# A three-layer feature-crossing network on one core: the lone chunk of layer 0 changes its arithmetic

### Which function is being tuned?

```python
x0 = xk = e
for idx, (W, b) in enumerate(params):          # three layers of 128 outputs
    z = jnp.einsum('bhd,bkd,hks->bsd', x0, xk, W) + b[None, :, None]
    z = jax.nn.relu(z)
    if idx != 2:
        half = z.shape[1] // 2
        xk = z[:, :half, :]
        direct.append(z[:, half:, :])
    else:
        direct.append(z)
logit = jnp.sum(jnp.concatenate(direct, axis=1), axis=-1)
h = jnp.concatenate([logit, dense_ctx], axis=1)
h = jnp.maximum(h @ W_top1 + b_top1, 0.0)
h = jnp.maximum(h @ W_top2 + b_top2, 0.0)
y = h @ W_top3
```

### What was edited?

Layer 0's lone chunk (chunk 6) becomes a kind of its own, "y". POOL still multiplies it, in the same place of its order. ScalarE now rounds the product to `y_hi` after the three groups of layer 0, VectorE makes `y_lo` = product - `y_hi` after the sum of layer 2's outputs, and TensorE takes the chunk as three FP32R matmuls, last in layer 0 instead of third of four. The first tile's layer 0 keeps the FP32 form. The chunk's weights are rounded and split once, ahead of the loop. The doubled half chunk is loaded by two transfers, one for each half of the partitions, in place of one with a repeating address. The weights of the final dense layers go into a part of `x0_pairs` that is no longer read, and their load is issued after layer 2 of tile 14 is read out, in place of at the head of the last tile.

```diff
-GROUPS = [[("s", 0, 2), ("s", 2, 2), ("p", 6, 1), ("s", 4, 2)],
+GROUPS = [[("s", 0, 2), ("s", 2, 2), ("s", 4, 2), ("y", 6, 1)],
...
+        wy_hi, wy_lo = (sb(f"wy_{part}", [P, LAYER], F32R) for part in ("hi", "lo"))
+        y_hi, y_lo = (sb(f"prod_y_{part}", [P, N], F32R) for part in ("hi", "lo"))
...
-        wt1_sb = sb("wt1_sb", [P, 2, H1])[:, :, :]
-        wt2_sb = sb("wt2_sb", [P, H1 // P, H2])[:, :, :]
+        spare = x0_pairs[:, TILES % 2]
+        wt1_sb = spare[:, 0:2, :]
+        wt2_sb = spare[:, 2:4, :].rearrange("p a (b n) -> p (a b) n", n=H2)
...
-                sp.dma_start(x0_pairs[:, parity, HALF_CHUNK, :],
-                             bass.AP(tensor=a.tensor,
-                                     offset=a.offset + (QUAD_ROW[q] + STEP * (HALF_CHUNK % QUAD)) * N,
-                                     ap=[[0, P // HALF], [N, HALF], [1, N]])
-                             ).then_inc(half_in[parity], 16)
+                for half in (slice(0, HALF), slice(HALF, P)):
+                    sp.dma_start(x0_pairs[half, parity, HALF_CHUNK, :],
+                                 bass.AP(tensor=a.tensor,
+                                         offset=a.offset + (QUAD_ROW[q] + STEP * (HALF_CHUNK % QUAD)) * N,
+                                         ap=[[N, HALF], [1, N]])
+                                 ).then_inc(half_in[parity], 16)
...
+            def round_y(t, p):
+                act.wait_ge(plain_ready, p + (PL[1] + 1))
+                nc.scalar.copy(y_hi[:, :], plain[:, plain_buffer(PL[1]), 0, :]).then_inc(y_rounded, 1)
...
-                act.wait_ge(split_used, used)
+                act.wait_ge(split_used if layer else plain_used, used)
...
-                if is_last(t):
-
-                    for out, source in ((wt1_sb, wt1[0:2 * P, :].rearrange("(c p) n -> p c n", p=P)),
...
                     if i == 2 and not (isinstance(t, int) and t == 0):
                         evacuate2(before, 1 - parity, s)
+                        if is_last(t):
+
+                            for out, source in ((wt1_sb, wt1[0:2 * P, :].rearrange("(c p) n -> p c n", p=P)),
...
                     for i in range(S[0]):
                         round_group(0, i, s, g + i, parity)
+                    round_y(t, at(act, t, P_TILE, PL[0]))
...
                     sum_over_d(1, direct2, t - 1 if isinstance(t, int) else dve.snap(t - 1),
                                acc_read[2], t, direct2_free)
+                if not is_last(t):
+
+                    dve.wait_ge(y_rounded, t + 1)
+                    nc.vector.tensor_tensor(y_lo[:, :], plain[:, plain_buffer(PL[1]), 0, :], y_hi[:, :].bitcast(F32),
+                                            ALU.subtract).then_inc(y_split, 1)
...
+                    elif kind == "y":
+
+                        pe.wait_ge(y_rounded, t + 1)
+                        for w in (wy_lo, wy_hi):
+                            nc.tensor.matmul(out, w[:, :], y_hi[:, :], start=False, stop=False)
+                        pe.wait_ge(y_split, t + 1)
+                        nc.tensor.matmul(out, wy_hi[:, :], y_lo[:, :], start=False, stop=True).then_inc(plain_used, 1)
```

More of the change, by code:

```diff
@@ L77, with of_kind @@
 WHOLE = [[(c, k) for what, c, k in groups if what == "d"] for groups in FIRST_GROUPS]
-def of_kind(kind, layer):
-    return [(c, k) for what, c, k in GROUPS[layer] if what == kind]
+def of_kind(kinds, layer):
+    return [(c, k) for what, c, k in GROUPS[layer] if what in kinds]
 S = [len(of_kind("s", layer)) for layer in range(3)]
-PL = [len(of_kind("p", layer)) for layer in range(3)]
+PL = [len(of_kind("py", layer)) for layer in range(3)]
 S_TILE, P_TILE = sum(S), sum(PL)
@@ L88 @@
 assert W[0] == S[0] and WHOLE[0] == of_kind("s", 0) and WHOLE[1] == of_kind("s", 1)[:W[1]]
-assert all([(c, k) for what, c, k in FIRST_GROUPS[layer] if what == kind] == of_kind(kind, layer)[skipped:]
-           for layer in range(2) for kind, skipped in (("s", W[layer]), ("p", 0)))
+assert all([(c, k) for what, c, k in FIRST_GROUPS[layer] if what in kinds] == of_kind(kinds, layer)[skipped:]
+           for layer in range(2) for kinds, skipped in (("s", W[layer]), ("py", 0)))
+assert of_kind("y", 0) == of_kind("py", 0) == [(CHUNKS0 - 1, 1)]
 S_START = -W[1]
@@ L208, in build @@
             sem("split_ready"), sem("hi_ready"), sem("lo_ready"), sem("split_used"))
+        y_rounded, y_split = sem("y_rounded"), sem("y_split")
         plain_ready, plain_used = sem("plain_ready"), sem("plain_used")
@@ L256, in build @@
         QUAD_INC = 16
+        HALF_INC = 32
         STORED_INC = 32
@@ L367, in multiply @@
             def multiply(layer, i, g, parity):
-                c, k = of_kind("p", layer)[i]
+                c, k = of_kind("py", layer)[i]
                 xk = x0_other if layer == 0 else xk_sb
@@ L383, in _ @@
             for i in range(PL[0]):
-                pool.wait_ge(quad_in[0][of_kind("p", 0)[i][0] // QUAD], QUAD_INC)
+                pool.wait_ge(quad_in[0][of_kind("py", 0)[i][0] // QUAD], QUAD_INC)
                 multiply(0, i, i - PL[0], 0)
@@ L406, in tile @@
                     if layer == 1:
-                        pool.wait_ge(quad_in[parity][of_kind("p", 1)[i][0] // QUAD], quads)
+                        pool.wait_ge(quad_in[parity][of_kind("py", 1)[i][0] // QUAD], quads)
                     if layer == 0 and not i:
@@ L410, in tile @@
                     if layer == 0:
-                        pool.wait_ge(quad_in[1 - parity][of_kind("p", 0)[i][0] // QUAD], next_quads)
+                        pool.wait_ge(quad_in[1 - parity][of_kind("py", 0)[i][0] // QUAD], next_quads)
                     if carries and n == P_TILE - 1:
@@ L445, in round_weights @@
             def round_weights(layer):
-                for i, (c, k) in enumerate(of_kind("p", layer) if layer else ()):
+                for i, (c, k) in enumerate(of_kind("py", layer) if layer else ()):
                     nc.scalar.copy(w_plain[layer][:, i, 0:k, :], w_sb[layer][:, c:c + k, :])
@@ L450, in round_weights @@
                     last = nc.scalar.copy(w_hi[layer][:, i, 0:k, :], w_sb[layer][:, c:c + k, :])
+                if layer == 0:
+                    last = nc.scalar.copy(wy_hi[:, :], w_plain[0][:, 0, 0, :])
                 if layer:
@@ L538, in tile @@
                 before = (t - 1) if isinstance(t, int) else act.snap(t - 1)
-                if is_last(t):
-                    for out, source in ((wt1_sb, wt1[0:2 * P, :].rearrange("(c p) n -> p c n", p=P)),
-                                        (wt2_sb, wt2.rearrange("(c p) n -> p c n", p=P)),
-                                        (wt3_sb[:, :], wt3), (bt2_sb[:, :], bt2)):
-                        load(out, source, mlp_loaded)
                 for i in range(W[1] if isinstance(t, int) and t == 0 else 0, S[1]):
@@ L548, in tile @@
                         evacuate2(before, 1 - parity, s)
+                        if is_last(t):
+                            for out, source in ((wt1_sb, wt1[0:2 * P, :].rearrange("(c p) n -> p c n", p=P)),
+                                                (wt2_sb, wt2.rearrange("(c p) n -> p c n", p=P)),
+                                                (wt3_sb[:, :], wt3), (bt2_sb[:, :], bt2)):
+                                load(out, source, mlp_loaded)
                     if i == 3 and not is_last(t):
@@ L580, in tile @@
                         evacuate(0, t + 1 if isinstance(t, int) else act.snap(t + 1), 1 - parity,
-                                 s + (S[1] + S[0]))
+                                 at(act, t, P_TILE, PL[0]) + (PL[1] + PL[0]))
             all_tiles(act, tile)
@@ L614, in _ @@
             dve.wait_ge(w0_loaded, 32)
-            for kind in "ps":
+            for kind in "ys":
                 for i, (c, k) in enumerate(of_kind(kind, 0)):
-                    out = w_plain[0][:, i, 0:k, :] if kind == "p" else w_sb[0][:, c:c + k, :]
+                    out = w_plain[0][:, i, 0:k, :] if kind == "y" else w_sb[0][:, c:c + k, :]
                     last = nc.vector.tensor_tensor(out, w_sb[0][:, c:c + k, :], w0m_sb[:, c:c + k, :], ALU.add)
@@ L629, in split_weights @@
                                                    w_hi[layer][:, i, 0:whole_chunks, :].bitcast(F32), ALU.subtract)
+                if layer == 0:
+                    last = nc.vector.tensor_tensor(wy_lo[:, :], w_plain[0][:, 0, 0, :], wy_hi[:, :].bitcast(F32),
+                                                   ALU.subtract)
                 if layer:
@@ L694, in tile @@
                 quads = at(dve, half, QUAD_INC, QUAD_INC)
+                halves = at(dve, half, HALF_INC, HALF_INC)
                 next_quads = at(dve, half, QUAD_INC, QUAD_INC * (1 + parity))
@@ L702, in multiply1 @@
                     if i == S[1] - 1:
-                        dve.wait_ge(half_in[parity], quads)
+                        dve.wait_ge(half_in[parity], halves)
                     multiply(1, i, s, i, parity)
@@ L772, in _, with contract @@
```

(6 more changed lines are left out.)

### Where does the old version spend its time?

One profiled execution on the slowest core, in us unless ns is written; L12 is line 12 of the kernel. 1 busy time (PEld: TensorE's weight loads), 2 busy tenths in 40 slices (PEclk: granted clock), 3 DMA queues, 4 the chain that ended last, 5 costly groups with the idle time before them and its releaser, 6 DMA issues.

```text
span 621.9 us, 7339 instructions
## 1 busy us (share of the span) xinstructions
PE 603.4 (97%) x2010; PEld 378.7 (61%) x2010; DVE 544.3 (88%) x507; ACT 351.6 (57%) x447; POOL 516.5 (83%) x324
## 2 busy tenths in 40 slices
PE   4897999999999999999999999999999999999998
PEld 1554566666666666666766666666666666666553
DVE  1567998989899998989899998989899998989652
ACT  4335647465565657566665657556665657556323
POOL 6695989989898999989898998989898999739160
PEclk9999999999999999999999999999999999999999
DMA  9769462817354471917345371916445281802000
GB/s 225 241 204 331 159 240 50 325 40 286 99 181 178 122 260 41 330 42 264 121 159 199 99 281 36 332 48 243 138 156 206 78 298 35 317 37 69 0 0 0
DMA packets 75276, 100.63 MB, mean 162 GB/s; under 512 B 15841, under 2 KB 30689, under 8 KB 75266
## 3 DMA queue, kind: packets, MB, share of 16 engines
q1 hardware_dynamic: 65568, 94.57, 43.7%
q10 hardware_dynamic: 4578, 4.66, 2.7%
q0 software_dynamic: 5120, 1.29, 1.6%
HBM read 94.10 MB, written 6.39 MB: 162 GB/s over the span
## 4 chain that ended last, share of the span: by engine, by line
PE 89%; DMA 4%; POOL 3%; issue 2%; ACT 1%; DVE 1%; SPq 0%; ACTq 0%; DVEq 0%
PE acc L794 41%; PE acc L804 30%; PE acc L809 16%; POOL gathered L362 3%; DMA x_scratch<-gathered 2%; PE split L879 1%; DMA gathered<-tables,rows_now 1%; DMA x_pairs<-x_scratch 1%; PE split L816 1%; ACT xk_sb L482 0%; DVE split L641 0%; DMA ids_sb<-ids 0%; ACT prod_hi L477 0%; PE xk_ps L884 0%; ACT xk_ps L482 0%
## 5 line engine op out<-in xcount | busy, mean ns | idle before, releaser
L371 POOL TENSOR_TENSOR plain<-x_pairs,xk_sb 128x1024 f32<-128x1024 f32 x144 | 341.6, 2399 | 37.3 <-ACT xk_sb L482 36.4
L477 ACT CAST prod_hi<-split 128x1024 fp32r<-128x1024 f32 x219 | 222.0, 1015 | 188.2 <-DVE split L641 178.6
L794 PE MATMUL acc<-plain,w_plain 128*128 128x512 f32 x608 | 284.2, 592 | 0.0
L650 DVE TENSOR_TENSOR prod_lo<-split,prod_hi 128x1024 fp32r<-128x1024 f32 x219 | 262.3, 1222 | 14.0 <-ACT prod_hi L477 13.7
L641 DVE TENSOR_TENSOR split<-x_pairs,xk_ps 128x1024 f32<-128x1024 f32 x219 | 257.8, 1222 | 18.9 <-ACT xk_ps L482 15.6
L804 PE MATMUL acc<-prod_hi,w_lo 128*128 128x512 f32 x438 | 230.1, 525 | 3.6 <-ACT prod_hi L477 3.6
L362 POOL DMA_INDIRECT gathered<-tables,rows_now x160 | 154.1, 963 | 39.3 <-issue 34.1
L794 PEld LDWEIGHTS acc<-plain,w_plain 128*128 128x128 f32 x608 | 114.8, 189 | 88.9 <-issue 77.1
L804 PE MATMUL acc<-prod_hi,w_hi 128*128 128x512 f32 x406 | 159.8, 394 | 0.0
L809 PE MATMUL acc<-prod_lo,w_hi 128*128 128x512 f32 x438 | 136.1, 392 | 2.0 <-DVE prod_lo L650 1.9
L804 PEld LDWEIGHTS acc<-prod_hi,w_lo 128*128 128x128 f32 x438 | 82.6, 188 | 51.9 <-issue 37.7
(11 more groups left out here) (43 smaller groups left out, 92.2 us busy)
## 6 DMA issues: line engine op xcount, KB each, us to landing
x_pairs<-x_scratch SPq DMA_DIRECT2D x62, 1024.0 KB, 6.9
x_pairs<-x_scratch SPq DMA_DIRECT2D x16, 768.0 KB, 8.9
x_scratch<-gathered SPq DMA_DIRECT2D x16, 360.0 KB, 2.8
x_pairs<-x_scratch SPq DMA_DIRECT2D x16, 256.0 KB
gathered<-tables,rows_now POOLq DMA_INDIRECT x160, 5.8
x_other<-x_scratch SPq DMA_DIRECT2D x32, 80.0 KB
x_pairs<-x_scratch SPq DMA_DIRECT2D x4, 512.0 KB, 5.5
x_other<-x_scratch SPq DMA_DIRECT2D x16, 96.0 KB
```

The costliest lines, as they stand in the source:

```text
L371: nc.gpsimd.tensor_tensor(plain[:, plain_buffer(g), 0:k, :], x0_pairs[:, parity, c:c + k, :], over_chunks(xk[:, parity, :], k), ALU.mult). ...
L477: nc.scalar.copy(prod_hi[:, buf, 0:k, :], split[:, psum_buffer(g), 0:k, :]).then_inc(hi_ready, 1)
L650: nc.vector.tensor_tensor(prod_lo[:, buf, 0:k, :], split[:, psum_buffer(g), 0:k, :], prod_hi[:, buf, 0:k, :].bitcast(F32), ALU.subtract).t ...
L794: last = nc.tensor.matmul(out, w_plain[layer][:, g, j, :], plain[:, slot, j, :], start=start, stop=(n == len(groups) - 1 and j == k - 1))
```

### How long did it take before?

| | before |
|---|---|
| median of 3 runs | 624.49 us (623.96 to 625.51) |
| the profiled execution's own time | 624.09 us |
| its span in the trace | 621.9 us |
| TensorE matmul busy | 603.4 us, 97% |
| VectorE busy | 544.3 us, 88% |
| ScalarE busy | 351.6 us, 57% |
| POOL busy | 516.5 us, 83% |
| the granted TensorE clock, mean | 1.00 |
| the chain that ended last | TensorE 89%, DMA 4%, POOL 3%, issue 2% |

### Did it help?

Run time went down by 0.65%.

| | before | after |
|---|---|---|
| median | 624.93 us (4 runs, 623.96 to 625.51) | 620.92 us (4 runs, 619.77 to 621.36) |
| ratio after/before | | 0.9935, 95% interval 0.992 to 0.995 |
| the profiled execution's own time | 624.09 us | 621.36 us |
| its span | 621.9 us | 619.2 us |
| VectorE busy | 544.3 us | 553.7 us |

What follows compares the result with a forecast made beforehand. The prediction took TensorE to bound the steady tile, busy for all of 35.30 us. The lone chunk's 15 x 0.17 = 2.5 us was the only gain: 624.5 - 2.5 = 622.0 us, between 620.8 and 624.8.

Steps and rivals of the forecast that it cites:

- adds an issue on SyncE, off the path: Half chunk's load: splitting it into two transfers adds an issue on SyncE, off the path; no time credited.
- The prediction's main term: Layer 0's lone chunk on TensorE: three FP32R matmuls, 0.69 us, replace two FP32 passes, about 0.86 us; 0.17 us less.
- the waits of 1.61 and 1.11 us: ScalarE's rounding, about 0.6 us, fits its 1.61 us wait; VectorE's subtraction, about 0.65, its 1.11, shortened to 0.94.
- The rival: VectorE's subtraction waits out one 0.94 us POOL gather per tile; 14 tiles of 0.47 us, 631 us; chance of slower 0.11.
- The later load of the final layers' weights: End of kernel: these weights load some 8 us later but still land before their use.
- 15 x 0.17: The 15 loop tiles preparing a next layer 0 each save 0.17 us, wholly on TensorE's path: 2.5 us.

### Why the prediction's time held, and which of its steps failed

**Main cause.** The change does two independent things that each make the kernel faster, and the larger is one that the prediction gave no time: the store of tile 1's gathered rows no longer waits for a slow transfer that runs on two of the 16 DMA engines. The half chunk's two transfers alone took the kernel from 625.09 to 622.06 us (ratio 0.9955, 0.9941 to 0.997). The new treatment of the lone chunk alone (its product split in two, three FP32R matmuls in place of the FP32 one, the half chunk still loaded by one transfer) took it to 623.96 us (0.9975, 0.9966 to 0.9985). Together they measured 4.0 us: 624.93 to 620.92.

**The half chunk's load.** The prediction said that splitting this load into two transfers "adds an issue on SyncE, off the path". That step failed. The one transfer with a repeating address ran at about 51 GB/s and a DMA share of 0.13 (40 to 42 us), where other loads reached 380 GB/s. In the head, the store of tile 1's gathered rows was queued behind it: 80 of its 640 packets of 576 bytes moved only from 42.4 to 44.0 us, when the slow transfer had ended, and the other 560 were through by 39.4. So tile 1's first load was issued at 44.64 us, against 42.38 after the change. At the end of that chain VectorE waited 3.11 us for `x_pairs` before, and 1.68 after:

```profile
51.19 1.23 DVE L641 TENSOR_TENSOR split<-x_pairs,xk_ps 128x1024 f32<-128x1024 f32 x1 [3.11 <-DMA x_pairs<-x_scratch]
```

```profile
49.14 1.23 DVE L666 TENSOR_TENSOR split<-x_pairs,xk_ps 128x1024 f32<-128x1024 f32 x1 [1.68 <-DMA x_pairs<-x_scratch]
```

With the single transfer kept but issued behind that store, for tile 0 alone, the kernel took 622.35 us against 625.04 (ratio 0.9952, 0.9932 to 0.9971): as much, within the intervals, without any second transfer. That the old transfer used two engines is read from its packets: from 39 to 42 us those of 2048 bytes take together 2.0 to 2.1 us in each microsecond. The trace does not name the engine of a packet. The Trainium skill, page "DMA: Bandwidth & Descriptors", section "Rules for kernel authors", says that an outermost dimension of few copies, such as a leading zero stride, confines a transfer to at most that number of engines. By that rule the old transfer used two of 16 at most; the share of 0.13 over the slow stretch (2/16 = 0.125) agrees.

**Why only in the head.** In the loop the same slow transfer runs ahead of nothing urgent: with the two transfers alone the period stayed at 35.20 us. Before the change the trace shows a stretch at 51 GB/s and a share of 0.17 from 124 to 128 us as well, and TensorE is busy all through it.

**TensorE's time for the lone chunk.** The prediction's main term, 0.86 - 0.69 = 0.17 us for each tile, had the mechanism right and was a little short: the period went from 35.20 to 35.00 us. The chunk itself takes the forecast 0.69 us. (The prediction read a spacing of 0.24 us off two rows and then reckoned with 0.23; measured are 0.22 to 0.24, 0.23 in the mean.) The missing 0.03 us is found in its neighbours, in one tile of each profile: the layer's other 18 FP32R matmuls took 4.10 us after (303.13 to 307.23, all in one row), and 4.14 before (12 from 304.22 to 306.97, and six behind the FP32 chunk, which stood 0.232 us apart). With the FP32 matmul put back and everything else kept, the period was 35.20 again, and with the FP32 chunk of the kernel before merely moved to the last place it was 35.20 too: the arithmetic is the cause, not the order.

**The added work is hidden in the steady loop, but not in the first tile.** The prediction placed the rounding and the subtraction in the waits of 1.61 and 1.11 us, with 0.3 left; measured they took 0.62 and 0.68 us, and in the steady tile VectorE still waited 0.30 us. The rival, that the subtraction would wait out a gather, did not come true: it takes 0.68 us in the 14 tiles where POOL gathers beside it and in the one where it does not. The Trainium skill, page "SBUF — State Buffer", section "Who interferes with whom", says that a VectorE instruction with two SBUF inputs contends with a GpSimd instruction that reads SBUF, not with one that only writes it; that the gathers cost it nothing here agrees with that only if descriptor writing counts as the latter, which no run here separates. The later load of the final layers' weights cost nothing either, as forecast: from VectorE's last sum of outputs to the end of the span are 15.0 us before and after.

**What the step "15 x 0.17" left out.** The forecast multiplied 0.17 us by the 15 layers that take the new form, 2.5 us, and so took all 15 as gain and nothing as price. The new treatment alone saved 14 x 0.20 = 2.8 us in the period, and the device time fell by 0.9 to 2.1. Two things are given back, both ahead of 130 us. In the first tile TensorE waits for VectorE anyway, and there the subtraction stands in VectorE's row without a gap: from one pair of VectorE's products (54.64 us before, 52.59 after) to the next (59.28, 57.77) are 5.18 us in place of 4.64, so 0.5 us. And in the profiles of the changed kernel and of the new treatment alone TensorE's granted clock falls to 0.50 (1.2 GHz) for 3.4 us, from 62.3 us in the one and 65.9 in the other. Shortly before, in 2 us (59 to 61, and 64 to 66), TensorE was busy for 0.09 us in the one and 0.77 in the other. From the first to the second of the rows that sum the outputs, the changed kernel took 26.28 us and the new treatment alone 26.00, against 24.76 before, and 24.76 also with all of the new work but an FP32 matmul, in whose profile the clock did not fall. That puts the price of the fall at 1.2 to 1.5 us in a run that has it. Windows of the new treatment alone (columns: us, then busy time and instructions of TensorE, its weight loads, VectorE, ScalarE and POOL, then the granted clock, the DMA share and GB/s):

```profile
64.00:66.00 2.00, 0.77 (x3) 0.71 (x4) 1.32 (x2) 1.98 (x3) 2.00 (x2) 0.97 0.13 50
66.00:68.00 2.00, 2.00 (x5) 1.16 (x4) 2.00 (x3) 0.01 (x1) 2.00 (x1) 0.50 0.13 51
68.00:70.00 2.00, 2.00 (x5) 0.80 (x3) 2.00 (x3) 1.24 (x2) 2.00 (x2) 0.68 0.81 211
```

Whether the change brings this fall on is open: the mean granted clock lies below 1.00 in 8 of 11 runs of the new treatment alone, and in 13 of 26 of the kernel before, of which no trace shows where. Among runs with a mean clock of 1.00 the medians are 624.90 us for the kernel before (13 runs) and 622.86 for the new treatment alone (3 runs): 2.0 us, close to 2.8 less the 0.5 of the first tile.

**So the time held in part by luck**, by two misses that partly offset each other: the lone chunk was credited 2.5 us and is worth 0.9 to 2.1, the load was credited nothing and is worth about 3.0. The range, 620.8 to 624.8, held 620.92 with 0.12 us to spare.

### What carries over to other kernels?

Read the address pattern of every transfer that a change touches, and look for stretches where the DMA share is a small fraction while a transfer is out: a leading repeated dimension of 2 left 14 of 16 engines idle here, by the share of 0.13. A slow transfer cost nothing in the steady loop and 3 us in the head, where a store that the next tile needs was queued behind it; moving it behind that store was, within the intervals, as good as making it fast. And credit a shorter period only for the tiles that run at that period: in the first tile another engine may set the pace, and work that is hidden later is paid there.

### What was not expected of the hardware?

A transfer on two engines holds back a store behind it for the part that goes through those two alone: 80 of 640 packets came 3 us after the rest, and the store as a whole counted as landed only with them. An issue on SyncE's queue can itself be slow: one store's issue took 3.7 us behind the slow transfer, and 0.6 us at most when the half chunk went as two. But with the two transfers alone one of the loads' issues took 3.6 us as well, so a long issue is no sign of the slow transfer. FP32R matmuls of 512 columns stood 0.228 us apart in a long row of them, and 0.232 us apart just behind an FP32 chunk.
